# Sequences stage: second norm's scaling moved to ScalarE, causal mask on two row groups at once, normed input placed elsewhere

### What is the reference?

```python
x_norm = rmsnorm(x, ln_w)                       # x is layernorm(h): "x_ln"; x_norm: "x_n"
latent = silu(x_norm @ w_comp)
q, k, v = split(latent @ w_qkv)                 # heads of 16, rmsnorm, rope, elu + 1
# linear attention with a decay, causal: the kernel does it in 3 chunks of 91 tokens,
# scores inside a chunk times a causal mask, a state for what lies before the chunk
out = rmsnorm(out_num / den, memn_w)
x = x + out @ w_proj * silu(latent @ w_outgate) # "x1" in the kernel
xn = rmsnorm(x, ffn_ln_w)                       # the second norm: "xn2"
x = x + (silu(xn @ w1) * (xn @ w2)) @ w3
h = h + x                                       # then layernorm and a router's top 2 of 8 experts
```

### Which lines change?

The three scalings of the second norm (x1 times its reciprocal root, into xn2) go from VectorE to ScalarE. On ScalarE the normed input (x_ln) goes from behind the latent to behind the squares of x1, and the scalings follow it, ahead of the copy of the attention's second chunk. The causal mask, which was four instructions of one row group (one PSUM bank) each per chunk, becomes two instructions of two row groups (two banks next to each other); the semaphore of the masks counts accordingly.

```diff
 def scores(self, q):
-    for r in range(4):
-        self.wait(sc_mm, 4 * q + r, 4 * NCH)
-        V.tensor_tensor(sm[:, q % 2, r, :].rearrange("p (g t) -> p g t", g=GR),
-                        bank[SC[r]][0:CH, 0:GR * CW].rearrange("p (g t) -> p g t", g=GR)[:, :, 0:CH],
-                        c("causal", CH).unsqueeze(1).to_broadcast([CH, GR, CH]), ALU.mult).then_inc(sc_d, 1)
+    for r in range(0, 4, 2):
+        self.wait(sc_mm, 4 * q + r + 1, 4 * NCH)
+        V.tensor_tensor(sm[:, q % 2, r:r + 2, :].rearrange("p r (g t) -> p r g t", g=GR),
+                        mem.psum[0:CH, SC[r]:SC[r] + 2, 0:GR * CW].rearrange("p r (g t) -> p r g t", g=GR)[:, :, :, 0:CH],
+                        c("causal", CH).unsqueeze(1).unsqueeze(1).to_broadcast([CH, 2, GR, CH]),
+                        ALU.mult).then_inc(sc_d, 1)
...
-def norm2(self):                       # VectorE
-    self.wait(x1_rs)
-    for q in range(NCH):
-        last = V.tensor_scalar(xn2[:, q, :], x1[:, q, 0:D], rr[:, 1, q:q + 1], None, ALU.mult)
-    last.then_inc(xn2_done, 1)
...
+def norm2(self):                       # ScalarE
+    self.wait(x1_rs)
+    for q in range(NCH):
+        last = A(xn2[:, q, :], x1[:, q, 0:D], ACT.Copy, scale=rr[:, 1, q:q + 1])
+    last.then_inc(xn2_done, 1)
...
 if b:                                  # ScalarE, period
     b.sumsq(1, x1, x1_done, x1_ss)
+if f:
+    f.norm_out(0, xln[:, f.lane])
+if b:
+    b.norm2()
 if a:
     a.sums(1)
...
 if f:
     f.x_t()
     f.latent()
-    if b:
-        b.wait(x1_done)
-    f.norm_out(0, xln[:, f.lane])
     f.qk(0, 1, 2)
...
-                self.wait(sc_d, 4 * (q - 1) + r, 4 * NCH)           # TensorE, scores
+                self.wait(sc_d, 2 * (q - 1) + r // 2, 2 * NCH)
...
-    self.wait(sc_d, 4 * q + 3, 4 * NCH)                             # TensorE, values
+    self.wait(sc_d, 2 * q + 1, 2 * NCH)
```

More of the change, by code:

```diff
@@ L868, in period_begin @@
                     a.scores(2)
-                if b:
-                    b.norm2()
                 if t:
```

### Where does the old version spend its time?

One profiled execution on the slowest core, in us unless ns is written; L12 is line 12 of the kernel. 1 busy time (PEld: TensorE's weight loads), 2 busy tenths in 40 slices (PEclk: granted clock), 3 DMA queues, 4 the chain that ended last, 5 costly groups with the idle time before them and its releaser, 6 DMA issues. The chain is left out here.

```text
span 2197.3 us, 47088 instructions
## 1 busy us (share of the span) xinstructions
PE 1969.8 (90%) x15392; PEld 1687.5 (77%) x15392; DVE 1360.2 (62%) x4675; ACT 1109.8 (51%) x2542; POOL 760.2 (35%) x702
## 2 busy tenths in 40 slices
PE   3899679999999999999999999994699999999997
PEld 3886457777677777767777776774699999999997
DVE  4221568787888878788887878864244444444442
ACT  2552455554655555565555556541354454455452
POOL 4100113343333334333333433333144444444444
PEclk9999579999999999999999999996799999999999
DMA  9861300100101011010101101011687787787784
GB/s 239 176 138 26 69 12 25 30 28 24 31 23 35 24 29 30 24 31 23 35 24 28 30 24 31 24 32 51 172 188 179 187 189 179 185 191 178 184 191 91
DMA packets 211700, 187.41 MB, mean 85 GB/s; under 512 B 52532, under 2 KB 192792, under 8 KB 211544
## 3 DMA queue, kind: packets, MB, share of 16 engines
q1 hardware_dynamic: 179480, 157.11, 26.9%
q0 software_dynamic: 32112, 29.23, 8.8%
HBM read 140.31 MB, written 48.09 MB: 86 GB/s over the span
## 5 line engine op out<-in xcount | busy, mean ns | idle before, releaser
L1578 POOL DMA_INDIRECT out<-task_out,task_ids x159 | 264.3, 1662 | 393.5 <-DVE task_out L1511 336.8
L1131 POOL DMA_INDIRECT dispatched<-rows,dest x192 | 232.4, 1211 | 322.7 <-DVE rows L850 263.7
L1620 PE MATMUL psum<-task_w,task_hidden 128*128 128x192 f32 x1908 | 318.9, 327 | 0.5 <-DVE task_out L1509 0.5
L1620 PEld LDWEIGHTS psum<-task_w,task_hidden 128*128 128x128 f32 x1908 | 308.9, 190 | 0.8 <-issue 0.8
L1290 PE MATMUL psum<-back_t,w 96*128 96x273 f32 x1024 | 249.4, 396 | 0.0
L1290 PEld LDWEIGHTS psum<-back_t,w 96*128 96x128 f32 x1024 | 195.0, 192 | 49.0 <-issue 11.2
L1547 ACT ACTIVATE task_hidden<-psum,task_b 128x384 f32<-128x384 f32 x318 | 183.0, 580 | 81.1 <-PE psum L1609 79.3
L1537 ACT ACTIVATE task_w_hi<-task_w 128x768 fp32r<-128x768 f32 x106 | 83.8, 837 | 250.2 <-DMA task_b<-expert_b 250.2
L742 DVE TENSOR_TENSOR scores<-psum,cst 91x273 f32<-91x273 f32 x384 | 142.2, 429 | 25.1 <-PE psum L1238 25.0
L1007 ACT ACTIVATE back_t<-psum 96x546 f32<-96x546 f32 x64 | 39.8, 622 | 226.5 <-PE psum L1169 226.5
L352 PE MATMUL psum<-w_class,pixels_t 128*128 128x192 f32 (+1 forms) x840 | 140.2, 333 | 11.9 <-DVE pixels_t L255 11.8
(11 more groups left out here) (213 smaller groups left out, 4645.1 us busy)
## 6 DMA issues: line engine op xcount, KB each, us to landing
task_w<-in_ffn_w SPq DMA_DIRECT2D x53, 576.0 KB, 4.2
task_w<-in_ffn_w SPq DMA_DIRECT2D x53, 384.0 KB, 4.3
task_w<-in_ffn_w SPq DMA_DIRECT2D x106, 192.0 KB, 4.5
pixels<-in_x SPq DMA_DIRECT2D x28, 672.0 KB, 11.8
task_rows<-dispatched SPq DMA_DIRECT2D x53, 288.0 KB, 3.3
h<-tokens SPq DMA_DIRECT2D x34, 204.8 KB
h_again<-tokens SPq DMA_DIRECT2D x34, 204.8 KB
out<-h SPq DMA_DIRECT2D x32, 204.8 KB
```

What stands on the lines that cost most here:

```text
L1131: PO.indirect_dma_start(out=mem.xs, out_offset=bass.IndirectOffsetOnAxis(ap=di[:, t.lane, q, j:j + 1], axis=0), in_=row[:, t.lane, j, q, : ...
L1578: nc.gpsimd.indirect_dma_start(out=out, out_offset=bass.IndirectOffsetOnAxis(ap=ids[:, u % 4, q:q + 1], axis=0), in_=ys[:, p, q, :], in_of ...
L1620: last = MM(DOWN[q % 2][:, 0:D], hid[:, p, m, q * 128:(q + 1) * 128], w2[:, p, m, :], start=(m == 0), stop=(m == NM - 1))
```

### How fast was the old version?

| what | value |
|---|---|
| TensorE (PE) busy over the span | 1969.8 us, 90% |
| VectorE (DVE), ScalarE (ACT), GpSimd (POOL) busy | 1360.2, 1109.8, 760.2 us |
| stretch 360 to 1520 us (sequences): PE, DVE, ACT busy | 1065.53, 922.60, 634.79 us of 1160 |
| first feed-forward matmul of two periods in a row (L1290) | starts at 706.46 and at 744.50 us |
| router's logits (L1316) | PE from 732.75, 1.23 us; read by DVE L821 at 735.34 |
| squares of x1 (L1002): last read of the sum | ACT at 732.45, 0.19 us |
| scores matmuls that wait for no mask (L1238, 24) | 0.75 us |
| squares of q, first chunk (L968) | ACT at 703.43, straight behind x_ln |

### Did it help?

Change in run time: -1.1%.

| | before | after |
|---|---|---|
| median | 2207.88 us (2203.15 to 2210.82, 4 runs) | 2182.31 us (2178.68 to 2187.69, 4 runs) |
| profiled execution, span | 2199.16, 2197.3 us | 2184.61, 2182.8 us |

The ratio is 0.9889 with a 95% interval of 0.9869 to 0.9910: 24.5 us, or 1.1%, less. The profile of before is of an execution 9 us under its median, so the spans differ by 14.5 us only.

A forecast was written before the change was run, and what follows sets the result against it. TensorE was taken to bound nearly everything in the sequences stage, so shortening its few waits pays: 2210.2 us less 6 (loop jump) and less 4 (mask), about 2200 us, between 2193 and 2210.

The forecast's parts named there:

- VectorE's loop jump: Sequences stage, every second period: VectorE reads logits 1.3 us earlier, saving 0.41 us in about 14 loops, near 6 us.
- the sum: Whole kernel: 2210.2 us less 6 for VectorE's jump and less 4 for the mask, about 2200 us.
- the third transpose: TensorE's third feature transpose, jump period: starts 38.45 us apart, matmuls ahead 38.04 apart, because VectorE hands over the gate argument late.
- The mask: First chunk's mask, pacing TensorE's next scores: two larger instructions save two starts, about 0.13 us, near 4 us over 32 sequences.
- The earlier normed input: ScalarE: normed input out of the way, so q and k are squared about 0.4 us earlier, helping the jump periods.
- ScalarE's new work: After the squares of x1: normed input and three scalings end near 735.4, before TensorE reaches the transposes at 735.79.
- the other outcome named: Second norm: ScalarE's normed rows come 0.6 us late, 32 periods lose 19 us against 10 gained, 2219 us; slower 0.11.

### Why was the prediction wrong in size?

The kernel before took 2207.88 us and the changed one 2182.31, ratio 0.9889 (0.9869 to 0.9910). The forecast was 2200 us, between 2193 and 2210: faster, but with a saving of 10 us where 24.5 were measured.

**The main cause of the measured gain is twofold.** In the sequences stage one period carries one sequence through TensorE, and every second one holds VectorE's loop jump. These periods became shorter, by 9 us in the traces (plain ones 38.04 to 37.92 us, those with the jump 38.53 to 37.96); and TensorE's clock no longer falls to 1.2 GHz in the middle of the stage, which is worth about as much or more. In the trace of before three stretches of 6.8 us at half clock made periods of 41.2 to 41.3 us and a shorter one made a period of 39.4; the trace of after has none of these, 8.2 us less. With three useless matmuls put into TensorE's wait for the first features, and nothing else changed, the kernel before took 2193.07 us against 2206.23, ratio 0.9943 (0.9923 to 0.9963), with the same plain and jump periods and no such stretch: the halved clock costs the timed runs some 12.6 us, and filling the wait ends it. The mean granted clock of the timed executions says the same: 0.954 to 0.959 in those seven of before, 0.962 to 0.965 with the useless matmuls, 0.960 to 0.966 with the change. And the kernel with the scalings on ScalarE and the wide mask, but the normed input left in place, has no such stretch either and took 2184.35 us beside those 2193.07: the 8.7 us between them fit the shorter periods.

**The step that failed: the sum priced TensorE's waits by their length and took its clock for given.** It said that the change pays where it shortens one of TensorE's few waits, and added 6 us for VectorE's jump and 4 for the mask; for the clock it had no term. The 10 us that it added up came as 9 in the shorter periods. The stretches at half clock stood in the page only as 9s among 9s (granted 0.98 in the whole stage). Each of them set in within about 2 us of the end of a wait of TensorE of 1.65 to 1.87 us for the first features (the first transposes of the q and k features) in a jump period; this wait, 1.63 us and more against 1.13 in plain periods, is also where the jump's delay reaches TensorE; the third transpose, at which the forecast read it, waits 0.60 us against 0.69. The Trainium skill, "TensorE: Matmul & The Clock Gate", section "What's actually happening", says that the clock gate goes by how busy the engine has been recently and knows two levels; with that the run with the useless matmuls agrees. Not every long wait had a stretch behind it: of before, waits of 1.83 and 1.81 us did not, and with the wide mask alone none of 1.51 to 1.73 us did. After the change the wait is mostly 1.05 to 1.3 us, at most 1.51, and no such stretch is left.

**The mask: right.** The step said that two instructions of twice the size save two starts, 0.13 us a period. They take 1.35 us instead of 1.47, and plain periods with the wide mask alone are 37.91 us instead of 38.04. What it missed is that the wide mask alone, 2187.70 us, ratio 0.9931 (0.9903 to 0.9958), also shortens jump periods, by 0.22 us, and takes the half-clock stretches away.

**VectorE's loop jump: the size right, the way only in part.** The step said that VectorE without the scalings reads the logits 1.3 us earlier, leaves the chain that delays TensorE, and takes 0.41 us off each jump period beside the mask's 0.12. Jump periods lost 0.57 us in all. But VectorE came back only 0.25 us earlier in the median, measured from ScalarE's latent; its idle time at the jump grew from 2.8 to 3.1 us to 3.8 to 4.2. The step had taken the jump's idle time for fixed. In the traces VectorE resumes 1.9 to 2.2 us behind an 8 KB packet of the DMA queue called "instruction"; before the change this packet moved 0.9 to 1.2 us into the jump, after it 1.7 to 2.3 us, when the two input loads issued just ahead of the jump were through, within 0.3 us. That it is VectorE's load, and not ScalarE's new order, that counts is shown by the changed kernel with three scalings for nothing on VectorE: 2192.65 us, ratio 0.9942 (0.9920 to 0.9963), jump periods 38.39 instead of 37.96. The Trainium skill, "Runtime: NRT & Kernel Launch", section "Instruction fetch mechanics", says that a taken branch out of the prefetched part must have its target fetched by DMA first; the 8 KB packet in each jump agrees.

**The earlier normed input: credited with something, worth nothing here.** The step counted 0.4 us of earlier squares into the jump periods. With scaling and mask changed and the normed input left behind the latent the kernel took 2184.35 us, ratio 0.9900, with the same 37.92 and 37.96 us periods. The move has two effects of its own in the traces. The second period of the stage took 44.1 to 45.9 us in the three kernels with the move and 39.1 to 40.6 in the five without it, and the granted clock from 300 to 340 us was 0.70 to 0.73 against 0.86 to 0.89. And it releases the load of the next input rows earlier, some 0.5 us behind another load of the same size and just when VectorE jumps: the instruction packet moves only when both are nearly or wholly through, and the jump takes 3.8 to 4.2 us instead of 3.1 to 3.6. With the three useless scalings on VectorE the two loads are still issued together, but VectorE jumps later, and the jump takes 2.8 to 3.1 us. So the moved normed input gives back part of what the freed VectorE gained; in the median period nothing of that is seen (37.96 us with it and without), only in what lies above the medians, 0.9 us against none.

**ScalarE's new work: right.** The step said that three scalings behind the normed input end before TensorE arrives. They took 1.13 us and ended 0.8 us ahead, and the other outcome named, the normed rows 0.6 us too late and 2219 us, did not happen.

**What does not add up by itself.** The wide mask alone saves 15 us, the scaling alone 14 (2188.61 us), useless matmuls 12.6, and all of the change 24.5. In the trace of each of them the stretches in the middle of the stage are gone, and that time can be saved only once. The shorter periods (9) and the halved clock (12.6) make 21.6 of 24.5 us. The trace of before is of an execution 9 us under the median; by the mean granted clock (0.956 in the median of 17 executions, 0.959 in the trace) an estimate is that the usual one has some 16 us more at half clock, about 8 us lost, though where these lie is not seen. What also stays open is which waits bring the clock down: their lengths overlap between those that do and those that do not. The three long stretches of before stand behind waits that end at 522.72, 908.33 and 1293.65, some 385 us or five loops apart, so where a wait falls may matter as well as its length; no run moved it alone.

### What carries over to other kernels?

Look for TensorE's granted clock period by period, not over the stage: a period that is some us longer than its neighbours, with the same waits, may hold a halved clock, and engines off the path can bring that on by lengthening one of TensorE's short waits. Test it by filling that wait with matmuls for nothing before crediting a change. And do not add the gains of single parts that may cure the same stretch.

### What did the runs show of the hardware that was not expected?

- In the trace of before TensorE waits 1.63 to 1.87 us for the first features in each of the 13 jump periods; four of these waits, of 1.65 to 1.87 us, were followed by up to 6.8 us at half clock; with waits of 1.51 to 1.73 us (the wide mask alone) none was. The same wait filled by 1.55 us of matmuls left the clock up (2193.07 us against 2206.23).
- The idle time at a loop jump is no constant: 2.8 to 3.1 us before, 3.8 to 4.2 after, 3.1 to 3.6 with the normed input left in place. It ends 1.9 to 2.2 us behind an 8 KB instruction packet, which moves late when input loads are in flight (8 KB packet at 738.24 before, with the load through at 737.2; at 738.74 after, with two loads in flight until then). Work taken off the engine ahead of the jump comes back only in part.
- Windows of 300 to 340 us show what the moved normed input did to the start of the pipeline; before, then after (granted clock third from the end):

```profile
300.00:340.00 40.00, 36.91 (x305) 28.57 (x305) 27.39 (x95) 22.11 (x58) 6.58 (x8) 0.89 0.06 17
```

```profile
300.00:340.00 40.00, 37.62 (x269) 27.68 (x269) 22.15 (x68) 21.24 (x53) 2.09 (x2) 0.73 0.04 12
```
